# Feed-forward inside the scan: a bank for the input transposes, low parts one slot later, high passes first, another order on ScalarE

## The diff under test

The input's transposes go to PSUM bank 2 instead of 6, which the hidden rows' transposes keep. The subtractions for the low parts move to one slot after the high part's copy and right behind that slot's scan tile. The gate and down products get a form that does all passes on the high part first and waits for the low part only then. ScalarE does the feed-forward's evictions before the projections' ones of the same slot. Two waits are added: the convolution's output on ScalarE for the `Relu` that reads the same buffer, and the first routed product for all expert weights. A wait for L1220 or L1224 is dropped at the transposes, where the bank is no longer shared.

```diff
--- before.py
+++ after.py
@@ -33,7 +33,7 @@
 
 
 
-IN_T, IN_HI, GATE, UP, TANH, HID, HID_T, HID_HI, DOWN, RES = 0, 1, 2, 3, 3, 4, 5, 6, 7, 8
+IN_T, IN_HI, IN_LO, GATE, UP, TANH, HID, HID_T, HID_HI, HID_LO, DOWN, RES = 0, 1, 2, 2, 3, 3, 4, 5, 6, 7, 7, 8
 FIRST = 15
 LAST_SLOTS = FIRST + 3 * (U - 1) + RES + 1
 
@@ -719,6 +719,7 @@
                     nc.scalar.activation(uu(n, X), PS[:, bank, :], ACT.Silu, bias=par[:, X, 3:4]).then_inc(S["u"], 1)
                     return
                 act.wait_ge(S["dlt"], (n - 1) * 2)
+                act.wait_ge(S["mx"], (n - 1) * 2 + X + 1)
                 nc.scalar.activation(vz[:, X, :], PS[:, bank, :], ACT.Identity, bias=par[:, X, 3:4]).then_inc(S["cvv"], 1)
 
             def silu(n):
@@ -826,7 +827,7 @@
                     nc.scalar.activation(flat(aT[:, u % 2, 0, :, :]), PS[:, 6, :], ACT.Copy).then_inc(S["atv"], 1)
                 if (u := tile_at(f, j, IN_HI)) is not None:
                     act.wait_ge(S["ht"], q + u + 1)
-                    nc.scalar.activation(flat(hT[:, u % 2, 0, :, :]), PS[:, 6, 0:D], ACT.Copy).then_inc(S["htv"], 1)
+                    nc.scalar.activation(flat(hT[:, u % 2, 0, :, :]), PS[:, 2, 0:D], ACT.Copy).then_inc(S["htv"], 1)
                 if (u := tile_at(f, j, TANH)) is not None:
                     act.wait_ge(S["gg"], q + u + 1)
                     nc.scalar.activation(sg[:, u % 2, :], PS[:, 4, :], ACT.Tanh, scale=0.5).then_inc(S["sgs"], 1)
@@ -845,6 +846,7 @@
             def slot(c, n, j):
                 if scanned(c):
                     scan_tile(c, n, j)
+                ffn_slot(c - 1, j)
                 if n is not None:
                     pro_slot(c, n, j)
                 if c == 0:
@@ -854,7 +856,6 @@
                         unit_zev(i)
                     if (i := unit_of(j, 4)) is not None:
                         unit_xev(i)
-                ffn_slot(c - 1, j)
                 if (k := piece(c, j)) is not None:
                     act.wait_ge(S[f"rin{k % 2}"], 16 * (k // 2 + 1))
                     if KD * 2 <= k < SHARED:
@@ -1215,14 +1216,6 @@
                 q = f * U
                 if (u := tile_at(f, j, HID + 2)) is not None and u % U == U - 1:
                     score_end((q + u) // U)
-                if (u := tile_at(f, j, HID_HI)) is not None:
-                    v.wait_ge(S["atv"], q + u + 1)
-                    V.tensor_tensor(flat(aT[:, u % 2, 1, :, :]), PS[:, 6, :], flat(aT[:, u % 2, 0, :, :]),
-                                    ALU.subtract).then_inc(S["atl"], 1)
-                if (u := tile_at(f, j, IN_HI)) is not None:
-                    v.wait_ge(S["htv"], q + u + 1)
-                    V.tensor_tensor(flat(hT[:, u % 2, 1, :, :]), PS[:, 6, 0:D], flat(hT[:, u % 2, 0, :, :]),
-                                    ALU.subtract).then_inc(S["htl"], 1)
                 if (u := tile_at(f, j, HID)) is not None:
                     v.wait_ge(S["rt"], q + u + 1)
                     V.tensor_copy(flat(LG[:, bass.ds(tok(f, u), 1), :]), PS[:, 7, 0:E]).then_inc(S["lgc"], 1)
@@ -1237,9 +1230,21 @@
                     v.wait_ge(S["y3"], q + u + 1)
                     V.tensor_tensor(Rt(f, u), Rt(f, u), PS[:, 7, D:2 * D], ALU.add).then_inc(S["r3"], 1)
 
+            def low_parts(f, j):
+                q = f * U
+                if (u := tile_at(f, j, HID_LO)) is not None:
+                    v.wait_ge(S["atv"], q + u + 1)
+                    V.tensor_tensor(flat(aT[:, u % 2, 1, :, :]), PS[:, 6, :], flat(aT[:, u % 2, 0, :, :]),
+                                    ALU.subtract).then_inc(S["atl"], 1)
+                if (u := tile_at(f, j, IN_LO)) is not None:
+                    v.wait_ge(S["htv"], q + u + 1)
+                    V.tensor_tensor(flat(hT[:, u % 2, 1, :, :]), PS[:, 2, 0:D], flat(hT[:, u % 2, 0, :, :]),
+                                    ALU.subtract).then_inc(S["htl"], 1)
+
             def slot(c, n, j):
                 if scanned(c):
                     scan_tile(c, j)
+                low_parts(c - 1, j)
                 if n is not None:
                     pro_slot(c, n, j)
                 if c == 0:
@@ -1611,8 +1616,16 @@
                     last = T.transpose(PS[:, bank, k * P:(k + 1) * P], src[:, k * P:(k + 1) * P], ident)
                 last.then_inc(S[sname], 1)
 
-            def product(o, n, lhs, wh, wl):
-
+            def product(o, n, lhs, wh, wl, low=None):
+
+                if low is not None:
+                    for k in range(n):
+                        T.matmul(o, lhs[:, 0, k, :], wh(k), start=(k == 0), stop=False)
+                        T.matmul(o, lhs[:, 0, k, :], wl(k), start=False, stop=False)
+                    pe.wait_ge(*low)
+                    for k in range(n):
+                        last = T.matmul(o, lhs[:, 1, k, :], wh(k), start=False, stop=(k == n - 1))
+                    return last
                 for k in range(n):
                     T.matmul(o, lhs[:, 0, k, :], wh(k), start=(k == 0), stop=False)
                     T.matmul(o, lhs[:, 0, k, :], wl(k), start=False, stop=False)
@@ -1634,12 +1647,9 @@
                 q = f * U
                 if (u := tile_at(f, j, IN_T)) is not None:
                     pe.wait_ge(S["h2"], q + u + 1)
-
-                    if there(f, u - 2):
-                        pe.wait_ge(S["atl"], q + u - 1)
-                    elif there(f, u - 1):
+                    if there(f, u - 1):
                         pe.wait_ge(S["htl"], q + u)
-                    transposes(6, Ht(f, u), "ht")
+                    transposes(2, Ht(f, u), "ht")
                 if (u := tile_at(f, j, UP)) is not None:
                     if n is not None and j - 1 in ITEM_AT[c]:
                         pe.wait_ge(S["pv"], n * ITEMS + ITEM_AT[c].index(j - 1) + 1)
@@ -1656,29 +1666,25 @@
                         pe.wait_ge(S["r3"], q + u - 1)
                     router(hT[:, u % 2], PS[:, 7, 0:E])
                 if (u := tile_at(f, j, GATE)) is not None:
-                    pe.wait_ge(S["htl"], q + u + 1)
+                    pe.wait_ge(S["htv"], q + u + 1)
                     if there(f, u - 1):
                         pe.wait_ge(S["a"], q + u)
-                    product(PS[:, 4, :], KD, hT[:, u % 2], lambda k: wgu(WSh, k, 0), lambda k: wgu(WSl, k, 0)) \
-                        .then_inc(S["gg"], 1)
+                    product(PS[:, 4, :], KD, hT[:, u % 2], lambda k: wgu(WSh, k, 0), lambda k: wgu(WSl, k, 0),
+                            (S["htl"], q + u + 1)).then_inc(S["gg"], 1)
                 if (u := tile_at(f, j, HID_T)) is not None:
                     pe.wait_ge(S["a"], q + u + 1)
-
-                    if there(f, u + 1):
-                        pe.wait_ge(S["htl"], q + u + 2)
-                    else:
+                    if there(f, u - 1):
                         pe.wait_ge(S["atl"], q + u)
                     a_transposes(u % 2, "atp")
                 if (u := tile_at(f, j, DOWN)) is not None:
-                    pe.wait_ge(S["atl"], q + u + 1)
+                    pe.wait_ge(S["atv"], q + u + 1)
 
                     if there(f, u + 1):
                         pe.wait_ge(S["lgc"], q + u + 2)
                     else:
                         pe.wait_ge(S["r3"], q + u)
                     product(PS[:, 7, D:2 * D], KF, aT[:, u % 2], lambda k: wdn(WSh, k, batch(u)),
-                            lambda k: wdn(WSl, k, batch(u))) \
-                        .then_inc(S["y3"], 1)
+                            lambda k: wdn(WSl, k, batch(u)), (S["atl"], q + u + 1)).then_inc(S["y3"], 1)
 
             def slot(c, n, j):
                 if scanned(c):
@@ -1867,6 +1873,8 @@
                         pe.wait_ge(S["a5"], s - 2)
                     else:
                         pe.wait_ge(S["a"], NT - 2 + s)
+                    if s == 1:
+                        pe.wait_ge(S["wrl"], 16 * E)
                     for half in range(2):
                         last = product(PS[:, bank5(s - 1) + half, :], KD, hT[:, p],
                                        lambda k: part(e, 2 * k + half, 0, FF),
```

## The computation

```python
h = layernorm(x) * (1 + ca) + sa
x = x + ga * attn(h)        # attn: in_proj, conv, silu, selective scan over 2048 steps, out_proj
h = layernorm(x) * (1 + cb) + sb
# feed-forward of h (4096 tokens x 256):
logits = h @ router_w.T
shared = silu(h @ shared_gate_w) * (h @ shared_up_w) @ shared_down_w      # 256 -> 512 -> 256
routed = top-1 of 8 experts, each 256 -> 512 -> 256, input scaled by sigmoid(logit)
x = x + gb * (shared + routed)
```

## Baseline

| | |
|---|---|
| time, median of 3 (lowest to highest) | 776.63 us (776.24 to 776.76) |
| profiled execution: its own time | 779.57 us |
| span of the profile, granted TensorE clock | 777.7 us, 0.912 |
| busy TensorE | 609.7 us, 78% |
| busy VectorE | 559.8 us, 72% |
| busy GpSimd | 425.7 us, 55% |
| busy ScalarE | 336.6 us, 43% |

### Profiler output for the unedited kernel

One profiled execution on the slowest core, in us unless ns is written; L12 is line 12 of the kernel. 1 busy time (PEld: TensorE's weight loads), 2 busy tenths in 40 slices (PEclk: granted clock), 3 DMA queues, 4 the chain that ended last, 5 costly groups with the idle time before them and its releaser, 6 DMA issues.

```text
span 777.7 us, 11064 instructions
## 1 busy us (share of the span) xinstructions
PE 609.7 (78%) x3187; PEld 358.0 (46%) x3232; DVE 559.8 (72%) x1130; ACT 336.6 (43%) x704; POOL 425.7 (55%) x431
## 2 busy tenths in 40 slices
PE   2577047787688668898678987989969999999994
PEld 1452034433233224454344544556545666666662
DVE  4647569898877767787899988765883666566664
ACT  0224345668743546445745455335413333333330
POOL 1103718664599645887567667534007766666622
PEclk9599557999888689999989999999988999999998
DMA  6801102323346634365347655892304323222310
GB/s 170 238 0 30 56 2 80 99 68 105 112 145 199 199 96 135 103 182 153 123 155 254 185 153 176 305 428 80 136 29 133 97 79 85 81 79 89 85 37 15
DMA packets 58157, 96.76 MB, mean 124 GB/s; under 512 B 11976, under 2 KB 29651, under 8 KB 56980
## 3 DMA queue, kind: packets, MB, share of 16 engines
q1 hardware_dynamic: 49540, 81.32, 32.4%
q0 software_dynamic: 5616, 14.43, 6.4%
q10 hardware_dynamic: 2944, 0.30, 0.3%
HBM read 70.58 MB, written 26.35 MB: 125 GB/s over the span
## 4 chain that ended last, share of the span: by engine, by line
PE 43%; DVE 16%; ACT 8%; issue 8%; POOL 4%; DMA 1%; DVEq 0%; POOLq 0%; ACTq 0%
PE PS L1618 9%; PE PS L1619 9%; PE PS L1617 8%; DVE WR L1179 5%; PE PS L1568 4%; PE PS L1624 3%; DVE PS L1172 3%; POOL WR L566 2%; PE PS L1511 1%; PE PS L1521 1%; PE PS L1559 1%; PE PS L1611 1%; ACT WR L796 1%; DVE av L1234 1%; DMA out<-yb,idout 1%
## 5 line engine op out<-in xcount | busy, mean ns | idle before, releaser
L566 POOL TENSOR_TENSOR WR<-WR 128x512 f32<-128x512 f32 x96 | 124.1, 1295 | 79.5 <-DVE WR L1179 74.3
L1179 DVE TENSOR_TENSOR_SCAN WR<-WR,PS 128x512 f32<-128x512 f32 x96 | 122.9, 1280 | 15.4 <-issue 6.7
L1568 PE MATMUL PS<-WR,CST 128*128 128x512 f32 x192 | 110.9, 662 | 3.2 <-POOL WR L566 3.0
L796 ACT ACTIVATE WR<-H,WR 128x512 f32<-128x512 f32 x96 | 68.8, 718 | 49.2 <-DVE WR L1179 49.0
L1559 PE MATMUL PS<-WR 96*128 96x512 bf16 x96 | 40.6, 425 | 50.9 <-DVE WR L1179 49.2
L1441 DVE TENSOR_TENSOR av<-sg,PS 128x512 f32<-128x512 f32 x39 | 26.8, 688 | 65.4 <-ACT sg L951 65.4
L612 POOL DMA_INDIRECT H<-xs,idin x39 | 39.6, 1015 | 58.9 <-DVEq L1350 47.4
L629 POOL DMA_INDIRECT out<-yb,idout x39 | 39.3, 1009 | 52.1 <-DVE yb L1455 38.9
L1172 DVE TENSOR_TENSOR PS<-H,PS 128x512 f32<-128x512 f32 x96 | 65.8, 686 | 0.0
L951 ACT ACTIVATE sg<-PS 128x512 f32<-128x512 f32 x39 | 23.3, 597 | 86.4 <-PE PS L1619 86.4
L1618 PE MATMUL PS<-WR,hT 128*128 x156 | 59.6, 382 | 1.2 <-issue 0.2
(11 more groups left out here) (248 smaller groups left out, 1567.2 us busy)
## 6 DMA issues: line engine op xcount, KB each, us to landing
WR<-crows SPq DMA_DIRECT2D x64, 192.0 KB, 3.3
WR<-wsp SPq DMA_DIRECT2D x8, 1536.0 KB, 13.8
WR<-crows SPq DMA_DIRECT2D x64, 128.0 KB, 3.2
WR<-in_L_ffn_gate_up_proj SPq DMA_DIRECT2D x32, 256.0 KB, 3.2
wsp<-yb SPq DMA_DIRECT2D x24, 256.0 KB, 2.1
wsp<-WR SPq DMA_DIRECT2D x24, 256.0 KB, 2.1
WR<-crows SPq DMA_DIRECT2D x64, 64.0 KB, 3.3
WR<-in_L_ffn_down_proj SPq DMA_DIRECT2D x16, 256.0 KB, 3.1
```

Of the source, the lines that this page charges most:

```text
L566: nc.gpsimd.tensor_tensor(g[:, k % 2, :], hs[:, k % NH, :], cs[:, k % NCS, :], ALU.mult).then_inc(S["g"], 1)
L796: nc.scalar.activation(dA[:, k % 2, :], dl(c, X), ACT.Exp, scale=Apar[:, i:i + 1]) \
L1179: V.tensor_tensor_scan(hs[:, k % NH, :], dA[:, k % 2, :], PS[:, i % 2, :], state[:, i:i + 1], ALU.mult, ALU.add).then_inc(S["sc"], 1)
L1568: T.matmul(PS[:, 3, :], ident, g[:, (c * NTILE + i) % 2, :], start=(i in (0, NA)), stop=(i in (NA - 1, NTILE - 1))).then_inc(S["y"], 1)
```

## Timing with the edit

Faster: a run takes 1.6% less time than it did.

The changed kernel takes 764.3 us (763.92 to 766.7, 4 runs) against 776.58 us (776.24 to 776.76, 4 runs): a ratio of 0.984, 95% interval 0.981 to 0.987. It is faster by 12.3 us.

The account below looks back on a forecast made before the run. The prediction took the handing over between VectorE, ScalarE and TensorE as the bound, with no engine full. It kept 14.4 and 0.6 us of VectorE's waits: 776.6 - 15.0 = 761.6, say 762 us, range 752 to 771 in 8 of 10.

Parts of the forecast that it names:

- What bounds the stage: From about 255 to 487 us no engine is full; VectorE and TensorE hand work back and forth, ScalarE between them.
- How much comes back: Of VectorE's 28.4 us of waits, 14.4 of the first 24.0 us and 0.6 of the last chunk's 4.4 are saved.
- What does it: Low parts computed one slot later, behind that slot's scan, take VectorE's 28.4 us of eviction waits off its queue.
- The way to the other side: ScalarE, awaiting TensorE's transposes, holds the next chunk's projection and step-size evictions: 18.7 us, giving 780 us; slower 0.07.
- The high passes first: Products start on the high parts, so the later low part does not hold TensorE; no size given.
- The bank of its own: Input's transposes no longer wait for L1220, 6.4 us on TensorE; the same loop, so not added.
- What follows the scan moves up whole: Everything after the scan is unchanged and starts earlier by the full saving; no size of its own.

## Afterwards

### Why the prediction was right, and where its steps missed

The prediction was 762 us (752 to 771); measured were 764.3 us against 776.58. Its sum took off 15.0 us, the measured difference is 12.3.

The main cause of the gain is that VectorE, in the stage in which the scan and the feed-forward share the slots, no longer waits for high-part copies that ScalarE makes in the same slot. These waits were 28.6 us and are 0. In 15.4 us of them the transposes had ended and the copy had not begun, as ScalarE was at other work of its queue; the rest was the transposes and the copies themselves. The waits that took their place grew by less, so that all waits of VectorE in the stage fell from 39.8 to 24.3 us, and the stage from 234.3 to 218.8 us. VectorE's own work stayed at 191 us. TensorE's clock in the stage was granted at 0.95 instead of 0.93 and its matmuls took 180.6 us instead of 188.3; what that adds to the gain isn't shown. With the low parts and ScalarE's order both put back, the waits for the copies were 28.7 us again and the kernel took 777.5 us, in the measurement in which the kernel before took 778.8.

*What bounds the stage* was said to be no engine, but the handing over between VectorE, ScalarE and TensorE. That held: no matmul, copy or subtraction was taken away, and the stage got shorter. The Trainium skill ("Perfetto Trace Analysis", section "Optimization Strategy") advises to find the gaps of an engine and the semaphore that each waits for; the list of VectorE's waits, with its 28.6 us for two copies, is such a search. The Trainium skill ("PSUM — Partial Sum Buffer", section "Engine vs sequencer instructions") calls ScalarE's queue a strict FIFO. The trace agrees: in the kernel before, a copy of 0.36 us stood behind six activations that took 3.1 us together (260.21 to 263.33 us). VectorE waited 5.1 us for it, 2.3 of them after the transposes had ended.

*How much comes back.* The prediction kept 14.4 us of 24.0 before the last chunk and 0.6 us of 4.4 in it, 15.0 in all. By the starts of the scan tiles it was 12.8 (tile 39 to tile 72: 151.0 to 138.1 us) and 2.7 (tile 72 to tile 95: 83.4 to 80.7 us), 15.5 in all. For the stage the sum is near, partly by luck: the last chunk was sized too small and the part before it too large. The reason given, that the hidden product would then wait for the up product and the router, was right: that wait went from 0.4 to 13.5 us, and with four of the up product's six matmuls left out it was 7.0 us and the kernel took 758.7 us. The wait that the sum did not see is the readout of y, which grew by 3.7 us because it had been hidden behind a wait that was removed.

*What does it.* Here two steps missed. The gain was put down to the low parts one slot later and behind the scan, and ScalarE's new order was named only as the danger. In fact that order by itself removes about half of the waits: with the low parts put back and that order kept, the kernel took 770.3 us, and the waits for the copies were 15.1 us, not 28.6. The two remedies overlap, since both take away the same waits. From 777.5 us with neither, ScalarE's order alone gives 7.2 us and the low parts' new placement alone 12.1 (765.4 us), both together, measured separately, 764.3. By the stage alone in the traces the order gives 12.0 us and the placement 11.8 of 15.4, so the share of each isn't settled. With the placement there, ScalarE's order adds about a microsecond in the median, which the intervals don't part from nothing; in the traces the stage is 3.6 us longer without it (222.47 against 218.84). And it isn't the later slot as such: with the low parts one slot later but at VectorE's old place in the slot, the kernel took 769.3 us, hardly less than the 770.3 with them in the early slot. What counts is their place right behind the scan, which a copy made in the slot before allows.

*The way to the other side* was ScalarE, standing at the eviction of the hidden rows' transposes and holding the projections' evictions behind it. It does stand there longer: 38.3 us in the stage, where it was 24.7, and 23.1 with ScalarE's order put back alone. But ScalarE is busy for only 125.7 of 218.8 us there, and the stage became shorter by this order, not longer (218.8 against 222.5 us). The price named, 18.7 us, did not come.

*The high passes first* were said to keep TensorE from standing for the later low part. They are not needed: with the products again waiting for the low part ahead of their first pass, the kernel took 765.0 us and the stage 219.1 us. In that run VectorE's waits for the logits and the readout were 13.7 and 7.5 us, as with the whole change (13.5 and 7.5). With the low part at VectorE's old place, where TensorE waits 2.1 us for the input's low part, the order of the passes wasn't tried.

*The bank of its own* was left out of the sum as the other end of the same loop. That held: own bank and new order of the passes alone took 777.5 us, as long as the kernel before. By the code it is a condition for the later slot, as the input's transposes fall into the slot before the one in which the hidden rows' low part is now taken from the same bank; that was not tried on its own.

*What follows the scan moves up whole.* Not quite, as far as the times tell, and this is why a stage that is 15.5 us shorter gives only 12.3 us. The traces can't say where the 3 us went. Outside the stage the two executions took the same, 543.4 us before and 543.5 after, but that of the kernel before was itself 3.0 us above its median, and not by its stage: with only the bank and the passes changed the stage took 234.3 us too, in an execution of 775.5 us. Over eight traces, those of the changed kernel's variants among them, this rest took 539.5 to 545.6 us, and the part from the last scan tile to the end 285.9 to 290.2, with the same instructions in it (one wait more than in the kernel before). Some of that goes with the clock: two executions were granted 0.96 in the 40 us after the last scan tile and have the longest ends, 290.2 us both; the others had 1.00 there. Whether the change also costs something in this rest stays open.

### What to carry to other kernels

A wait of one engine for a short copy on another is often no matter of the copy but of its place in the other's in-order queue. Look at what stands ahead of it, then either move the copy forward or take the result one slot later at a place where it is surely there. Here each alone shortened the stage by about 12 us and both together by 15.4. Moving the copy forward helps only with the part of the wait in which its input was already there (15.4 of 28.6 us); look at that before counting on it.

Removed waits are not a gain until the next one is known: of 28.6 us, 15.5 came back in the stage and 12.3 in the time. An instruction that follows a long wait may have a wait of its own hidden behind it. And test parts that only look necessary: of four parts, two (the bank, the passes) bring no time by themselves, and the passes none with the others either.

### What the runs showed of the hardware

TensorE's granted clock was 0.83 from 492.6 to 502.6 us in the profile of the changed kernel and 1.00 at nearly the same work in the kernel before (510 to 520 us), with TensorE busy for 8.07 and 8.06 of 10 us. The 0.83 is a mean between the levels of 1.2 and 2.4 GHz, so the lower one was granted for a part of these 10 us. Ahead of it TensorE had been busy for 9.95 of 10 us:

```profile
482.60:492.60 10.00, 9.95 (x78) 7.55 (x78) 7.68 (x18) 3.72 (x8) 1.45 (x2) 1.00 0.99 421
492.60:502.60 10.00, 8.07 (x46) 5.09 (x46) 5.81 (x21) 2.66 (x5) 5.86 (x7) 0.83 1.01 433
```

```profile
500.00:510.00 10.00, 9.95 (x78) 7.57 (x78) 7.66 (x18) 3.70 (x8) 1.45 (x2) 1.00 1.00 421
510.00:520.00 10.00, 8.06 (x53) 5.04 (x54) 6.14 (x21) 3.21 (x6) 5.87 (x7) 1.00 1.01 433
```

The first pair of rows is of the changed kernel, the second of the one before, where an equally busy stretch was followed by full clock. In the 10 us at 0.83 the trace has 46 matmuls, at full clock 53. From the last scan tile to the end the changed kernel's trace is 2.3 us longer (290.2 against 287.9); how much of that is the dip isn't shown. An effect of this size can't be read from one trace of each kernel.
